# Top-64 attention with DMA-placed head rows and no filler matmuls between groups; local attention's third bf16 part by VectorE

## What was changed

In top-64 attention: `kf` and `qf` are filled by GpSimd with their constants and then written by DMAs from the SP queue (16 for the keys, 32 for the queries in each batch), in place of the matmuls with `sa_sel`, which is no longer loaded; `qf` gets a slot for each of the four groups. The `keep_busy` calls go for every group but the first, and the four ahead of `before`. `seen` moves from behind the last block to between the blocks, with the third part of `front` between its calls. The sums of `before` go to banks 4 to 6 for groups after the first, and `before` no longer waits for the last contest; `weigh` waits for the contests instead of the first sum's copy. In local attention the third part is the output of VectorE's subtraction itself, and two of the four first subtractions (blocks 1 and 3) are GpSimd's.

```diff
@@ -1234,7 +1234,8 @@
                         if g == 0:
-                            t.wait_ge(s["part"], 2 * TB + c + 1)
+                            t.wait_ge(s["part"], TB + c + 1)
+                            t.wait_ge(s["last"], c + 1)
@@ -1275,11 +1276,11 @@
-                for i in range(3):
+                for i in range(2):
...
                         if i:
-                            a.wait_ge(s["left"], (i - 1) * TB + c + 1)
+                            a.wait_ge(s["less" if c % 2 else "left"], c // 2 + 1)
@@ -1298,6 +1299,10 @@
                 g.tensor_copy(hm[:, (RG - 1) * H:RG * H], env.head_mask[:, :]).then_inc(s["hm"], 1)
+                for c in range(1, TB, 2):
+                    g.wait_ge(s["part"], c + 1)
+                    x = D[:, c, :, :].rearrange("p (g r) h -> p g (r h)", r=TG)
+                    g.tensor_tensor(x, x, D3[:, c, :, 0, :], ALU.subtract).then_inc(s["less"], 1)
@@ -1327,11 +1332,13 @@
                                     ALU.mult).then_inc(s["pn"], 1)
-                for i in range(2):
-                    for c in range(TB):
-                        v.wait_ge(s["part"], i * TB + c + 1)
-                        x = D[:, c, :, :].rearrange("p (g r) h -> p g (r h)", r=TG)
-                        v.tensor_tensor(x, x, D3[:, c, :, i, :], ALU.subtract).then_inc(s["left"], 1)
+                by_row = lambda c: D[:, c, :, :].rearrange("p (g r) h -> p g (r h)", r=TG)
+                for c in range(0, TB, 2):
+                    v.wait_ge(s["part"], c + 1)
+                    v.tensor_tensor(by_row(c), by_row(c), D3[:, c, :, 0, :], ALU.subtract).then_inc(s["left"], 1)
+                for c in range(TB):
+                    v.wait_ge(s["part"], TB + c + 1)
+                    v.tensor_tensor(D3[:, c, :, 2, :], by_row(c), D3[:, c, :, 1, :], ALU.subtract).then_inc(s["last"], 1)
@@ -1675,7 +1682,7 @@
         kf = sb("k_rows", [P, NG, S])
-        qf = sb("q_rows", [P, 2, S])
+        qf = sb("q_rows", [P, NG, S])
@@ -1710,7 +1717,29 @@
+        def summed(m, j):
+            return ps[j if m == 0 else 4 + j]
...
         with nc.Block() as block:
+            @block.sync
+            def _(sp):
+                sp.wait_ge(s["kfz"], 1)
+                sp.wait_ge(s["tke"], 1)
+                for h in range(H):
+                    m, i = divmod(h, G)
+                    sp.dma_start(kf[R * i:R * i + HD, m, :], kt[HD * h:HD * h + HD, :]).then_inc(s[f"kf{m}"], 16)
+                sp.wait_ge(s["qfz"], 1)
+                sp.wait_ge(s["tke"], 2)
+                for h in range(H):
+                    m, i = divmod(h, G)
+                    sp.dma_start(qf[R * i:R * i + HD, m, :], qt[HD * h:HD * h + HD, :]).then_inc(s[f"qf{m}"], 16)
+                sp.wait_ge(s["mxn"], 1)
+                for h in range(H):
+                    m, i = divmod(h, G)
+                    sp.dma_start(qf[R * i + HD:R * i + 2 * HD, m, :], mxn[HD * h:HD * h + HD, :]).then_inc(s[f"qf{m}"], 16)
+                for m in range(NG):
+                    sp.wait_ge(s[f"qf{m}"], 2 * 16 * G)
@@ -1729,16 +1758,9 @@
-                for m in range(NG):
-                    if m < 2:
-                        t.wait_ge(s["tke"], 2)
-                    else:
-                        t.wait_ge(s["kfe"], m - 1)
-                    t.matmul(ps[4 + m % 2][:, :], sel[:, m, HD:HD + P], kt[:, :], start=True, stop=True).then_inc(s["kfp"], 1)
...
-                    t.wait_ge(s["kfe"], m + 1)
+                    t.wait_ge(s[f"kf{m}"], 16 * G)
@@ -1749,7 +1771,7 @@
                     if x == 0:
-                        t.wait_ge(s["kfe"], NG)
+                        t.wait_ge(s["tke"], 2)
@@ -1762,10 +1784,6 @@
-                def q_rows(m, bank):
-                    t.matmul(bank[:, :], sel[:, m, HD:HD + P], qt[:, :], start=True, stop=False)
-                    t.matmul(bank[:, :], sel[:, m, 0:P], mxn[:, :], start=False, stop=True).then_inc(s["qfp"], 1)
@@ -1815,12 +1829,9 @@
                         t.wait_ge(s["qwe"], m + 1)
+                        t.wait_ge(s["ed"], G * m + 2)
                         turn_group(ps[3], lambda at: flat(qss)[:, at:at + P], G * m, "qsp")
-                        t.wait_ge(s["k2e"], 2 * m + 2)
-                        turn_group(ps[1], lambda at: flat(kss)[:, at:at + P], G * m, "ksp")
-                        t.wait_ge(s["qme"], m + 1)
-                        if m >= 1:
-                            q_rows(m, ps[0])
+                        turn_group(ps[2], lambda at: flat(kss)[:, at:at + P], G * m, "ksp")
@@ -1833,17 +1844,18 @@
                     n = G * m + i
-                    if i >= 2:
-                        keep_busy(max(2 * m - 1, 0), 3)
+                    if i >= 2 and m == 0:
+                        keep_busy(0, 3)
...
                         t.wait_ge(s["wd"], 2 * TB)
-                    elif i % 2 == 0:
-                        t.wait_ge(s["qfe"], m + 1)
+                    elif i < 2:
+                        t.wait_ge(s["k2e"], 2 * m + 2)
+                        t.wait_ge(s["qwe"], m + 1)
+                        t.wait_ge(s["qme"], m + 1)
+                    elif i == 3:
+                        t.wait_ge(s["qse"], m + 1)
                         t.wait_ge(s["kse"], m + 1)
-                    else:
-                        t.wait_ge(s["k2e"], 2 * m + 2)
-                        t.wait_ge(s["qse"], m + 1)
@@ -1864,7 +1876,7 @@
                         t.wait_ge(s["rse"], NG)
-                        t.wait_ge(s["qfe"], 1)
+                        t.wait_ge(s["ce"], 2)
@@ -1879,24 +1891,25 @@
-                    t.wait_ge(s["wa"], 2 * TB * (m + 1))
-                    t.wait_ge(s["wd"], 2 * TB * (m + 1))
+                    t.wait_ge(s["wa"], 2 * TB * (m + 1) - 1)
+                    t.wait_ge(s["wd"], 2 * TB * (m + 1) - 1)
+                    if m >= 1:
+                        t.wait_ge(s["se"], 2 * TB * m)
+                        t.wait_ge(s["ex"], TB * (2 * m + 1))
...
                                 at = (j * H + h) * R + HD * (1 - x)
-                                ins = t.matmul(ps[j][R * i:R * i + R, :], ko_flat[:, at:at + R], won[:, h // 2 % 3, h % 2, x, j, :],
+                                ins = t.matmul(summed(m, j)[R * i:R * i + R, :], ko_flat[:, at:at + R], won[:, h // 2 % 3, h % 2, x, j, :],
...
                     m, n = p // 2, TB * p + jt
-                    if n == 0:
-                        t.wait_ge(s["ce"], 2)
                     if jt == 0 and p % 2 == 0:
-                        t.wait_ge(s["qfe"], m + 1)
+                        t.wait_ge(s[f"qf{m}"], 2 * 16 * G)
@@ -1907,7 +1920,7 @@
                         ins = t.matmul(ps[6 + hh][:, 0:width[jt]], kf[r, m, jt * P:(jt + 1) * P],
-                                       qf[r, m % 2, jt * P:S], start=False, stop=True, skip_group_check=True)
+                                       qf[r, m, jt * P:S], start=False, stop=True, skip_group_check=True)
@@ -1943,7 +1956,8 @@
                     if m + 1 < NG:
-                        t.wait_ge(s["cta"], m + 2)
+                        t.wait_ge(s["wa"], 2 * TB * (m + 2))
+                        t.wait_ge(s["wd"], 2 * TB * (m + 2))
@@ -1976,11 +1990,15 @@
                         score(2 * m + 1, jt)
-                        if more and jt < 3:
+                        if more and jt < 2:
                             front(m + 1, jt)
+                        if more and jt == 2:
+                            seen(m + 1, 0)
+                            seen(m + 1, 1)
                         if more and jt == 3:
-                            for i in range(G):
-                                seen(m + 1, i)
+                            seen(m + 1, 2)
+                            front(m + 1, 2)
+                            seen(m + 1, 3)
@@ -1994,7 +2012,6 @@
                     if more:
-                        keep_busy(2 * m + 2, 4)
@@ -2010,9 +2027,6 @@
                 a.activation(qt[:, :], ps[4][:, :], ACT.Copy).then_inc(s["tke"], 1)
-                for m in range(NG):
-                    a.wait_ge(s["kfp"], m + 1)
-                    a.activation(kf[:, m, :], ps[4 + m % 2][:, :], ACT.Identity, bias=col[:, 0:1]).then_inc(s["kfe"], 1)
@@ -2054,11 +2066,6 @@
                         a.activation(qs[:, m % 2, :], ps[3][:, :], ACT.Copy).then_inc(s["qse"], 1)
-                        if m >= 1:
-                            if m >= 2:
-                                a.wait_ge(s["sc"], 2 * TB * (m - 1))
-                            a.wait_ge(s["qfp"], m + 1)
-                            a.activation(qf[:, m % 2, :], ps[0][:, :], ACT.Copy).then_inc(s["qfe"], 1)
@@ -2071,7 +2078,7 @@
                         a.wait_ge(s["va"], 2 * TB * m)
-                    a.activation(ct[:, 0, :], ps[0][:, :], ACT.Copy).then_inc(s["cta"], 1)
+                    a.activation(ct[:, 0, :], summed(m, 0)[:, :], ACT.Copy).then_inc(s["cta"], 1)
@@ -2114,6 +2123,7 @@
                 pool = Chain(g, s["pc"])
```

(39 more changed lines are left out.)

## The computation

```python
def _L3_attn_ref(x, wq, wk, wv, wo):     # top-64 attention, 4 x 512 tokens, 16 heads of 8
    q = _sparsify_last_dim_topk(proj(wq), feature_keep)
    k = _sparsify_last_dim_topk(proj(wk), feature_keep)
    v = _sparsify_last_dim_topk(proj(wv), feature_keep)
    scores = jnp.einsum('bhqd,bhkd->bhqk', q, k) / math.sqrt(HEAD_DIM)
    scores = jnp.where(causal[None, None], neg_inf, scores)
    topk_vals, topk_idx = jax.lax.top_k(scores, k_keep)
    sparse_scores = _scatter_last(jnp.full_like(scores, neg_inf), topk_idx, topk_vals)
    attn = jax.nn.softmax(sparse_scores, axis=-1)
    out = jnp.einsum('bhqk,bhkd->bhqd', attn, v)
    ...
def _L1_attn_ref(x, w_qkv, w_out, rel_emb):     # local attention, window of 32
    scores = (content + rel_scores) / math.sqrt(hd)
    mask = (j > i) | (i - j >= LOCAL_WINDOW)
    attn = jax.nn.softmax(jnp.where(mask[None, None], -jnp.inf, scores), axis=-1)
    out = jnp.einsum('bhij,bhjd->bhid', attn, v)
    ...
x = _layernorm(x + _L1_attn_ref(x, L1_attn_w_qkv, L1_attn_w_out, L1_attn_rel_emb), axis=-1)
...
x = _layernorm(x + _L3_attn_ref(x, L3_attn_wq, L3_attn_wk, L3_attn_wv, L3_attn_wo), axis=-1)
```

## The kernel as it stood

| | before |
|---|---|
| median of 3 executions | 4002.81 us (3998.6 to 4007.97) |
| profiled execution, its own time | 4006.54 us |
| its span | 4004.7 us |
| mean granted clock of TensorE | 0.845 |
| PE busy | 3260.3 us, 81% of the span |
| PE weight loads (PEld) | 1608.9 us, 40% |
| DVE busy | 2465.2 us, 62% |
| ACT busy | 1505.4 us, 38% |
| POOL busy | 992.4 us, 25% |

### Its profile

The page is one execution under the profiler, slowest core; times in us unless marked ns, Lnnn a source line. Parts: engine busy times, 40 slices in busy tenths (PEclk is TensorE's granted clock), DMA queues, the critical chain, the costliest instruction groups (busy, mean ns, idle before and its releaser), DMA issues. The chain is left out here.

```text
span 4004.7 us, 47347 instructions
## 1 busy us (share of the span) xinstructions
PE 3260.3 (81%) x17712; PEld 1608.9 (40%) x17712; DVE 2465.2 (62%) x3663; ACT 1505.4 (38%) x2290; POOL 992.4 (25%) x585
## 2 busy tenths in 40 slices
PE   5788888888777799689798689798688798688897
PEld 1222222222235566345245345245345245245345
DVE  1898888888875433655655554655645664645664
ACT  3444444444423333222443222443223443223442
POOL 1666666666640000030300020300020300110200
PEclk7788888898877799899698798698799698798698
DMA  1000000000000100200000200000200000200000
GB/s 50 0 1 6 6 1 12 1 1 1 1 2 3 39 18 18 94 1 1 1 1 1 92 1 1 1 1 1 92 1 1 0 1 1 91 1 1 1 1 4
DMA packets 21883, 54.92 MB, mean 14 GB/s; under 512 B 7405, under 2 KB 13007, under 8 KB 19612
## 3 DMA queue, kind: packets, MB, share of 16 engines
q1 hardware_dynamic: 21660, 51.96, 3.5%
HBM read 50.91 MB, written 1.05 MB: 13 GB/s over the span
## 5 line engine op out<-in xcount | busy, mean ns | idle before, releaser
L238 POOL TENSOR_TENSOR mamba_states<-mamba_states,mamba_c_of_state 128x1024 f32<-128x1024 f32 x256 | 601.4, 2354 | 395.2 <-DVE mamba_states L203 395.2
L203 DVE TENSOR_TENSOR_SCAN mamba_states<-mamba_da,bank 128x1024 f32<-128x1024 f32 x256 | 584.8, 2284 | 7.9
L285 ACT ACTIVATE mamba_da<-bank 128x1022 f32<-128x1022 f32 x256 | 261.6, 1022 | 573.7 <-PE bank L392 455.1
L380 PE MATMUL bank<-mamba_dtu,mamba_selectors 32*128 32x512 f32 x1024 | 378.9, 743 | 56.5 <-DVE mamba_states L203 56.5
L165 DVE TENSOR_TENSOR bank<-bank,mamba_b_of_state 128x1024 f32<-128x1024 f32 x256 | 311.9, 1218 | 153.9 <-PE bank L380 152.4
L392 PE MATMUL bank<-mamba_dt,mamba_a_of_state 32*128 32x512 f32 x1024 | 378.7, 739 | 4.0 <-ACT mamba_da L285 4.0
L804 POOL MEMSET x3context_t_three_times<- 128x9 f32 x4 | 0.4, 106 | 795.8 <-POOLq L2301 795.8
L380 PEld LDWEIGHTS bank<-mamba_dtu,mamba_selectors 32*128 32x128 f32 x1024 | 102.7, 208 | 217.9 <-DVE mamba_states L203 108.3
L2249 DVE SCALAR_TENSOR_TENSOR sa_exp<-bank,sa_exp 128x1024 f32<-128x1024 f32 (+3 forms) x128 | 105.3, 823 | 118.1 <-PE bank L1936 117.1
L2241 DVE TENSOR_SCALAR sa_won<-bank 128x1024 f16<-128x1024 f32 x128 | 153.8, 1220 | 37.5 <-PE bank L1877 37.5
L407 PE MATMUL bank<-mamba_states,mamba_selectors 128*32 128x512 f32 x1024 | 175.4, 768 | 1.4 <-POOL mamba_states L238 1.4
(11 more groups left out here) (481 smaller groups left out, 6677.0 us busy)
## 6 DMA issues: line engine op xcount, KB each, us to landing
lt_decay<-in_lt_decay SPq DMA_DIRECT2D x4, 4096.0 KB, 16.6
gm_w<-in_gm_w SPq DMA_DIRECT2D x8, 1024.0 KB, 5.8
moe_w<-in_moe_w SPq DMA_DIRECT2D x18, 256.0 KB, 2.7
lt_wq<-in_lt_wq SPq DMA_DIRECT2D x4, 1024.0 KB, 18.6
mamba_w_x_and_taps<-in_mamba_taps SPq DMA_DIRECT2D x4, 640.0 KB, 3.9
lt_rope<-in_lt_rope SPq DMA_DIRECT2D x4, 512.0 KB, 17.7
lt_wo<-in_lt_wo SPq DMA_DIRECT2D x4, 512.0 KB, 20.4
mamba_w<-in_mamba_w SPq DMA_DIRECT2D x4, 404.0 KB, 4.3
```

The costliest lines, as they stand in the source:

```text
L203: v.tensor_tensor_scan(hs[:, g % RH, :, :].rearrange("p f s -> p (f s)"), dA[:, g % RD, :, :].rearrange("p f s -> p (f s)"), psU(g).rearra ...
L238: p.tensor_tensor(h, h, Cn[:, task % 2, None, :].broadcast_to([P, 2, S]), ALU.mult).then_inc(s["m_hc"], 1)
L285: a.activation(dA[:, i % RD, :, 1:S], psA[:, :, 1:S], ACT.Exp).then_inc(s["m_da"], 1)
L380: ins = t.matmul(psU(i)[:, j, :], sU[rows, q, :], dtu[rows, k % 2, f, :], start=True, stop=True)
```

## On the chip

Faster: a run takes 0.57% less time than it did.

| | before | after |
|---|---|---|
| median of 5 executions | 4002.81 us (3994.85 to 4010.63) | 3981.58 us (3977.44 to 3985.47) |
| ratio to before | | 0.9943, 95% interval 0.9925 to 0.9961 |
| profiled execution, its own time | 4006.54 us | 3977.89 us |
| its span | 4004.7 us | 3976.1 us |
| mean granted clock | 0.845 | 0.826 |

What follows compares the result with a forecast made beforehand. TensorE was taken to set the pace in steady top-64 attention. Per batch, 13.5 us from three steps, 5.5 at the start and 1.5 in local attention make 20.5, 82 in four; less a tenth, 74: 3929 us, range 3895 to 3972.

Steps and rivals of the forecast that it cites:

- the tenth: Whole kernel: a tenth taken off the 82 us gain for lower granted clock without fillers and for new waits, leaving 74 us.
- the strongest way to the other side: Top-64 steps: clock falling from 0.93 to about 0.7 costs 120 us over twelve steps, kernel about 4041 us; slower given 0.06.
- Matmuls taken off TensorE's list: Steady top-64 attention: TensorE sets the pace, so removed matmuls shorten each step almost one for one, 4.5 us a step.
- the query products: Top-64 steps: each step loses the two placing products of the queries, about 1.9 us.
- The fillers: Top-64 steps: removing two sets of three fillers and the four of 1.89 us saves 1.4 and 1.2 us a step.
- the key placement: Start of top-64 attention: 5.01 us of TensorE ahead of the ranking goes, 3.5 us of it kept as gain.
- the placing of the first query pair: Start of top-64 attention: 2.7 us in which everything waits goes, 2 us of it kept as gain.
- the third round of split copies: Local attention: the 5.51 us splitting tail of ScalarE copies loses its third round, about 1.5 us less a batch.

## Review

### Why the prediction was wrong

The forecast was 3929 us (3895 to 3972); measured were 3981.58 us against 4002.81, a gain of 21 us instead of 74. Its direction held, in part by luck, as shown below. Times of a batch are of the third of the four. A step is the stretch of TensorE from one `weigh` to the next (the first from the first `value`); a batch has three.

**The step that failed** is the tenth, about 8 us, taken off the sum "for lower granted clock without the fillers and for waits that take their place". Top-64 attention ran at a mean clock of 0.80 or 0.81 in each batch before and of 0.70 or 0.71 after, about 180 us more at half clock in the four batches. At 0.26 us lost for each (the estimate below) that is about 47 us. The prediction had named the clock as the strongest way to the other side; it should have been a term of the sum. There it was priced at 10 us a step for a fall from 0.93 to 0.7, which is 0.54 us for each us at half clock, twice what was measured. Another term was missing: the move of `seen` between the blocks stood in the sum at nothing, and cost 0.69% of the time.

**The main cause of the outcome** is the granted clock, which fell when the fillers were taken out: these 47 us, where 8 us had been taken off for clock and waits together, are the larger part of the shortfall of 53 us. The change is made of parts of opposite sign. The DMA placing, with the freed wait and local attention, gains: with the order of calls and the fillers put back the kernel took 3944.61 us, a ratio of 0.9829 (0.9809 to 0.9849). Taking the fillers out and moving `seen` gives 1.1% of the time back, to 0.9943 (0.9925 to 0.9961). In the two later steps of a batch the granted clock went from 0.95 and 0.93 to 0.66 and 0.71, and they from 38.85 and 39.18 us to 42.00 and 41.49 us, with 14 matmuls less in each. With both put back the clock was 0.91 and they took 37.35 and 37.32 us.

The two parts were run apart. With only the order put back the kernel took 3955.74 us, 0.9874 (0.9855 to 0.9893): taking out the fillers cost 0.45%, net of the matmuls that it saves, and the new order 0.69%. The fillers' part is the clock, as taking them alone out of the kernel before shows: its three steps went from a clock of 0.83, 0.95 and 0.93 to 0.63, 0.74 and 0.69, and the kernel became slower, 1.0116 (1.0099 to 1.0133). The order's part is mostly not the clock: the mean of the execution was 0.826 with the new order and 0.828 with the old. What makes it up stays open.

**Matmuls taken off TensorE's list would shorten the steps almost one for one, 4.5 us a step.** Right in kind at an equal clock, but too large; as measured, the twelve steps grew by about 11 us together instead of losing 54. Two steps with the same matmuls, in the changed kernel with four fillers added, took 42.66 us at a clock of 0.66 and 35.04 us at 1.00, so each us at half clock costs 0.26 us, an estimate from this one pair. Taken to the full clock by that, the second step is 38.85 - 0.26 x 3.9 = 37.8 us before and 42.00 - 0.26 x 28.6 = 34.6 us after: 3.2 us less by work, 7.4 - 1.0 = 6.4 us more by the clock. Of the 3.2 us the query products with the freed wait are 2.2 (the step with order and fillers put back, 37.35 us at 0.91, is 35.6 us at the full clock; the forecast had 1.9). The fillers were priced at 2.6 us; without them and with the moved calls only 1.0 us came off. In the first step TensorE stood for 0.61 us on VectorE's eviction and for 1.30 us on ScalarE's copy.

The Trainium skill, "TensorE: Matmul & The Clock Gate", section "What's actually happening", says that "the default state is throttled, and activity releases the throttle". By that rule work that nobody reads can pay, and the traces agree: without the fillers, and with nothing else changed, the steps ran at 0.63 to 0.74 instead of 0.83 to 0.95.

**At the start of the stage, 3.5 us less by the key placement and 2 us less by the placing of the first query pair.** The first came out at 4.25 us: up to the first key row the third batch took 21.57 us instead of 25.82. The query pair takes 2.67 us in the trace before, and everything was held to wait for it; the ranking that it ends took 35.84 us instead of 36.31, only 0.47 us less. The windows view of that stretch, before and then after:

```profile
3130.36:3166.67 36.31, 32.58 (x105) 8.81 (x105) 25.57 (x36) 22.86 (x39) 24.18 (x20) 0.58 0.00 0
```

```profile
3111.76:3147.60 35.84, 32.10 (x100) 8.50 (x101) 27.09 (x37) 20.86 (x36) 28.00 (x21) 0.51 0.11 20
```

The clock is lower here too, and VectorE is busy 1.5 us longer. In the kernel before, the clock was 0.73 over the 5.36 us up to the first key row, which hold the eight placing matmuls, and 0.97 over the 4.64 us behind; without them it was 0.50 in the first 4.24 us of the ranking. A gain that was not forecast is 1.1 us by `before` not waiting for the last contest: from the end of the ranking to the first of its matmuls 11.87 us instead of 13.00, and TensorE's wait ahead of that matmul 0.61 us instead of 1.75. The stretch behind it, up to the first `value`, took 1.6 us more, 20.69 us at a clock of 0.64 against 19.08 at 0.75.

**In local attention about 1.5 us less in a batch, by the third round of split copies.** Measured 0.44 us: from its first matmul to ScalarE's first copy of turned weights the third batch took 55.43 us instead of 55.87. Over the whole sublayer, up to the first matmul of the next, it is 94.77 us instead of 95.03. ScalarE's, VectorE's and GpSimd's timelines of the kernel after show the tail:

```profile
2866.37 2.90 ACT L1284 ACTIVATE la_weights_parts<-la_weights 128x512 bf16<-128x512 f32 x5 [1.31 <-DVE la_weights L1333]
2871.40 0.59 ACT L1290 ACTIVATE la_weights_t<-bank 96x512 bf16<-96x512 f32 x1 [2.13 <-PE bank L1239]
```

```profile
2863.20 1.20 DVE L1333 TENSOR_TENSOR la_weights<-la_weights,la_sum 128x512 f32<-128x512 f32 x1
...
2865.64 0.69 DVE L1333 TENSOR_TENSOR la_weights<-la_weights,la_sum 128x512 f32<-128x512 f32 x1
...
2867.69 3.21 DVE L1341 TENSOR_TENSOR la_weights_parts<-la_weights,la_weights_parts 128x512 bf16<-128x512 f32 x4 [0.15 <-ACT la_weights_parts L1284]
```

```profile
2862.70 1.15 POOL L1305 TENSOR_TENSOR la_weights<-la_weights,la_weights_parts 128x512 f32<-128x512 f32 x1 [46.18 <-ACT la_weights_parts L1284]
```

From the start of the last split copies to the first copy of turned weights it is 5.03 us now and was 5.94 us: 0.9 us. The end of it in the kernel before, where the copies started at 2880.66:

```profile
2886.60 0.59 ACT L1289 ACTIVATE la_weights_t<-bank 96x512 bf16<-96x512 f32 x1 [0.43 <-PE bank L1238]
```

Half a us of the gain is paid ahead of it: while GpSimd subtracts, VectorE's multiplication of the same shape takes 1.20 us instead of 0.69. The Trainium skill, "GPSIMD Engine Reference", section "1. Specifications", says that GpSimd's SBUF interfaces are shared with VectorE, with contention for its instructions with two SBUF inputs; the 1.20 us against 0.69 agree. No kernel was run with local attention alone changed.

**Where the rest of the gain is.** Top-64 attention and local attention give 3.5 + 0.44 us in the third batch, but the batch, from one local attention to the next, is 6.9 us shorter (590.67 to 583.78). The next stage, cross attention, whose code did not change, took 37.11 us instead of 41.28, at a clock of 0.89 instead of 0.77. The shared MoE ahead of top-64 attention, unchanged too, took 1.3 us more.

It is so in every batch. Up to the first matmul of the sublayer behind it, this cross attention took 49.4 us in each batch before and 45.4 us in each after: 16 us of the 28.6 us that lie between the two profiled executions. Top-64 attention in all four batches, 1002.5 us before and 989.0 us after, gives 13.5 us. Nor does the shorter cross attention need the DMA placing: with only the fillers taken out of the kernel before it took 45.4 us in three batches and 47.1 us in one. So more than half of the measured gain is luck of where a stretch at half clock falls, and no step of the prediction stands behind it.

Open: what exactly lets the clock fall. The 1.3 us gap alone is not it (filled, the kernel took 3978.08 us, and the clock was 0.65 and 0.66 in two steps of three), and neither is the wait of 0.6 us ahead of it, which stood in a step at 0.65 and in one at 1.00. Nor was it told apart why the two later steps have 4 to 6 us at half clock in the kernel before and 24 to 29 us in the changed one, or what makes up the order's own cost.

### What to carry to other kernels

Before taking filler matmuls out, read the granted clock of that stretch with and without them, and price the half-clock time as a term of the sum: here, taking ten fillers out of each step of the kernel before made the steps 3.5 to 5.5 us longer. Put a filler only where it waits for nothing, on a bank and tiles that are long free; with the calls moved, fillers behind a late semaphore waited 1.56 us themselves, and the kernel took 4029.16 us with them and 3981.58 us without. When a change has several parts, time them apart: here the best kernel was the change without two of its parts, 3944.61 us against 3981.58. And compare the stages whose code did not change: here one of them gave more than half of the gain.

### What was not expected

A DMA of 16 KB from the SP queue costs 0.67 us to issue, so 16 of them take 10.7 us, and the 48 of a batch about 33 us. The SP queue's timeline of the kernel after:

```profile
3107.66 10.72 SPq L1730 DMA_DIRECT2D sa_k_rows<-sa_k_t  x16
3118.50 10.64 SPq L1735 DMA_DIRECT2D sa_q_rows<-sa_q_t  x16
```

It hid here: the ranking's first matmuls, which read the keys' first group, wait 0.49 us for a DMA, and the first matmuls that read the query rows come 29 us after the last issue. And removing fillers cost more where the rest of the kernel was as before (1.16%) than where the placing matmuls had gone as well (0.45%, from 0.9829 to 0.9874). Why was not tested.
